# A Mamba scan with an fp8 projection: the chain from xn to Softplus at other slots, and the rounding step as four maxima with an accumulator output

## The diff under test

Three things differ. The slots of the pieces from xn to Softplus, of the D and fp8 additions and of the later pieces are other ones. For chunks after the first, xn is multiplied by 2^20 on its way (in the scale and bias of the normalisation), and ScalarE takes that factor out where it copies xnT and BT; so the exponent bits, with a half bit set for the factor 1.5, already have the size that the rounding needs, and the step is a maximum alone, done for one of four blocks at a time, with a second output, a running maximum that nothing reads. GpSimd's rounding waits for two blocks. The last chunk's store is split into four, one for each block of rows.

```diff
--- before.py
+++ after.py
@@ -27,6 +27,8 @@
 EPS = 1e-5
 FP8_MAX = 448.0
 EXPONENT_HIGH = 0x7F80
+HALF_BIT = 0x0040
+LIFT = 2.0 ** 20
 ROUND = 1.5 * 2.0 ** 20
 FP8_LEAST_NORMAL = 2.0 ** -6
 NCREP = 3
@@ -47,21 +49,21 @@
 STORE_AT = 4
 
 
-PE_AT = {"xnT0": 0, "xnT1": 2, "xnT2": 4, "xnT3": 6, "dbl": 8, "pre0": 17, "pre1": 18, "pre2": 22, "pre3": 23,
-         "BT": 25, "turn0": 30, "turn1": 33, "turn2": 36, "turn3": 39}
-PROJECT_AT = [8, 10, 12, 14]
-D_AT = [38, 44, 49, 57]
-FFN_AT = [20, 26, 34, 35, 41, 42, 46, 47]
-
-ACT_AT = {"xnT0": 2, "xnT1": 4, "xnT2": 6, "xnT3": 8, "dbl": 16,
-          "soft0": 22, "soft1": 23, "soft2": 26, "soft3": 27,
-          "BT": 30, "norm0": 46, "norm1": 49, "norm2": 52, "norm3": 55}
-
-TWO_DECAYS = range(16, 22)
-NO_DECAY = range(22, 28)
-
-DVE_AT = {"power0": 3, "power1": 5, "power2": 7, "power3": 8, "step": 16,
-          "turn0": 33, "turn1": 36, "turn2": 39, "turn3": 42}
+PE_AT = {"xnT0": 0, "xnT1": 1, "xnT2": 5, "xnT3": 6, "dbl": 10, "pre0": 19, "pre1": 20, "pre2": 26, "pre3": 27,
+         "BT": 30, "turn0": 33, "turn1": 36, "turn2": 39, "turn3": 42}
+PROJECT_AT = [10, 12, 14, 16]
+D_AT = [41, 47, 50, 57]
+FFN_AT = [22, 24, 29, 31, 35, 38, 44, 45]
+
+ACT_AT = {"xnT0": 3, "xnT1": 4, "xnT2": 8, "xnT3": 9, "dbl": 19,
+          "soft0": 24, "soft1": 25, "soft2": 29, "soft3": 30,
+          "BT": 34, "norm0": 49, "norm1": 52, "norm2": 55, "norm3": 58}
+
+TWO_DECAYS = range(17, 24)
+NO_DECAY = range(24, 31)
+
+DVE_AT = {"power0": 2, "power1": 3, "power2": 7, "power3": 8, "step0": 11, "step1": 13, "step2": 15, "step3": 17,
+          "turn0": 36, "turn1": 39, "turn2": 42, "turn3": 45}
 
 TAKE_AT = [9, 10, 11, 12]
 
@@ -189,6 +191,7 @@
         ident = sb("ident", [P, P])
         diagD = sb("diagD", [P, NC, P])
         one_r = sb("one_r", [2, 2], F32R)
+        unused = sb("unused", [P, chunks * NC])
         WxT = sb("WxT", [P, NC, 96])
         WdtT = sb("WdtT", [P, D])
         wq = sb("wq", [P, NC, D], BF16)
@@ -323,6 +326,7 @@
         D_added = sem("D_added")
         diagD_ready = sem("diagD_ready")
         stored = sem("stored")
+        last_stored = [sem(f"last_stored{i}") for i in range(NC)]
 
         block = ctx.enter_context(nc.Block())
 
@@ -411,9 +415,12 @@
                         load_crep(step)
 
             for_chunks(sp, body)
-            sp.wait_ge(y_taken, chunks * NC)
-            sp.dma_start(out_dram[chunks - 1], xt[:, (chunks - 1) % NX]).then_inc(stored, 16)
-            sp.wait_ge(stored, 16 * chunks)
+            for i in range(NC):
+                sp.wait_ge(y_taken, (chunks - 1) * NC + i + 1)
+                sp.dma_start(out_dram[chunks - 1][:, i], xt[:, (chunks - 1) % NX, i]).then_inc(last_stored[i], 16)
+            sp.wait_ge(stored, 16 * (chunks - 1))
+            for i in range(NC):
+                sp.wait_ge(last_stored[i], 16)
 
         @block.gpsimd
         def _(pool):
@@ -439,7 +446,7 @@
             def round_up(Q, q, half):
 
                 cs = halves_of[half]
-                pool.wait_ge(step_ready, Q + 1)
+                pool.wait_ge(step_ready, NC * Q + 2 * half + 2)
                 g.tensor_tensor(shift[:, cs], xnT[:, q, cs], xq[:, q, cs], ALU.add).then_inc(shifted, 1)
 
             def round_back(Q, q, half):
@@ -502,7 +509,7 @@
                     bank = take(kind, K, name)
                     wait(act, D_added, (Q - 1) * NC)
                     wait(act, shifted, 2 * (Q - 1))
-                    a.activation(xnT[:, q, i], bank[:, :], ACT.Copy).then_inc(xnT_ready, 1)
+                    a.activation(xnT[:, q, i], bank[:, :], ACT.Copy, scale=1.0 / LIFT if Q else 1.0).then_inc(xnT_ready, 1)
                 elif what == "dbl":
                     bank = take(kind, K, name)
                     wait(act, c_stored, 16 * Q)
@@ -510,7 +517,7 @@
                 elif what == "BT":
                     bank = take(kind, K, name)
                     a.activation(BT[:, q], bank[:, 0:NC * 96].rearrange("p (i m) -> p i m", i=NC)[:, :, BC0:BC0 + NS],
-                                 ACT.Copy).then_inc(BT_ready, 1)
+                                 ACT.Copy, scale=1.0 / LIFT if Q else 1.0).then_inc(BT_ready, 1)
                 elif what == "soft":
                     if i == 0 and kind != "pro":
                         a.preload_act_table_set("softplus")
@@ -767,12 +774,18 @@
                 dve.wait_ge(xnT_ready, NC * Q + i + 1)
                 v.tensor_scalar(xq[:, q, i].bitcast(U16),
                                 bank[:, :].bitcast(U16).rearrange("p (l two) -> p l two", two=2)[:, :, 1],
-                                EXPONENT_HIGH, None, ALU.bitwise_and).then_inc(power_ready, 1)
-
-            def step(Q, q):
-
-                dve.wait_ge(power_ready, NC * Q + NC)
-                v.tensor_scalar(xq[:, q], xq[:, q], FP8_LEAST_NORMAL, ROUND, ALU.max, ALU.mult).then_inc(step_ready, 1)
+                                EXPONENT_HIGH, HALF_BIT, ALU.bitwise_and, ALU.bitwise_or).then_inc(power_ready, 1)
+
+            def whole_step():
+
+                dve.wait_ge(power_ready, NC)
+                v.tensor_scalar(xq[:, 0], xq[:, 0], FP8_LEAST_NORMAL, ROUND, ALU.max, ALU.mult).then_inc(step_ready, NC)
+
+            def step(Q, q, i):
+
+                dve.wait_ge(power_ready, NC * Q + i + 1)
+                v.tensor_scalar(xq[:, q, i], xq[:, q, i], FP8_LEAST_NORMAL * ROUND, None, ALU.max, ALU.max,
+                                accum_out=unused[:, Q * NC + i:Q * NC + i + 1]).then_inc(step_ready, 1)
 
             def take_Y(Q, i):
 
@@ -854,8 +867,8 @@
             link(v.reciprocal(scales[:, 6:7], scales[:, 2:3]))
             link(v.tensor_tensor(scales[:, 4:5], scales[:, 2:3], scales[:, 3:4], ALU.mult))
             link(v.reciprocal(scales[:, 5:6], scales[:, 4:5]))
-            v.tensor_scalar(own_rstd[:, :], own_rstd[:, :], scales[:, 2:3], None, ALU.mult)
-            link(v.tensor_scalar(nmr[:, :], nmr[:, :], scales[:, 2:3], None, ALU.mult))
+            v.tensor_scalar(own_rstd[:, :], own_rstd[:, :], scales[:, 2:3], LIFT, ALU.mult, ALU.mult)
+            link(v.tensor_scalar(nmr[:, :], nmr[:, :], scales[:, 2:3], LIFT, ALU.mult, ALU.mult))
             dve.sem_inc(rstd_scaled, 1)
             v.tensor_scalar(WxT[:, :, :], WxT[:, :, :], scales[:, 6:7], None, ALU.mult).then_inc(Wx_scaled, 1)
             v.tensor_scalar(xnT[:, 0], xnT[:, 0], scales[:, 2:3], None, ALU.mult).then_inc(Wx_scaled, 1)
@@ -882,7 +895,7 @@
                             v.tensor_scalar(xq[:, 0].bitcast(U16), upper_half(xnT[:, 0]), EXPONENT_HIGH, None,
                                             ALU.bitwise_and).then_inc(power_ready, NC)
                         if kind == "first" and slot == 1:
-                            step(0, 0)
+                            whole_step()
                         if kind == "first" and slot == 5:
                             bias_rows()
                         if kind != "last":
@@ -893,7 +906,7 @@
                                 elif what == "power":
                                     power(kind, K, K + 1, 1 - q, i)
                                 else:
-                                    step(K + 1, 1 - q)
+                                    step(K + 1, 1 - q, i)
 
             for_chunks(dve, body)
             for i in range(NC):
```

## What the kernel has to compute

```python
xn = layernorm(u)
x_dbl = xn @ W_x.T                                   # 96 columns: 64 rank, 16 B, 16 C
delta_r, Bm, Cm = split(x_dbl, [64, 80])
delta = softplus(delta_r @ W_dt.T + b_dt)
A_bar = exp(delta[..., None] * -exp(log_A))
b_el  = delta[..., None] * Bm[:, :, None, :] * xn[..., None]
h     = scan(h = A_bar * h + b_el)                   # along the 1024 rows
attn  = einsum("bldn,bln->bld", h, Cm) + xn * D_param
ffn   = fake_quant_fp8(xn) @ fake_quant_fp8(weight).T + bias   # e4m3, one scale for the whole tensor
out   = u + attn + ffn
```

## Where the time went without the edit

| what | value |
|---|---|
| median of 3 runs (lowest to highest) | 996.47 us (996.1 to 999.46) |
| the profiled execution: its time, span of the slowest core | 1001.03 us, 999.2 us |
| busy share of the span: ScalarE, VectorE, TensorE, GpSimd | 91%, 89%, 86%, 70% |
| shares of the chain that ended last: VectorE, TensorE, ScalarE, GpSimd, issue | 31%, 26%, 23%, 11%, 6% |
| a scan without and with state, VectorE, mean | 1204 ns, 1263 ns |
| a decay and a bT on ScalarE, mean | 715 ns, 716 ns |
| store of one chunk of 1,024 KB, issue to landing, median | 8.1 us |
| load of one row of C, 256 KB in SBUF, issue to landing, median | 3.9 us |

### Profiler output for the unedited kernel

One profiled execution on the slowest core, in us unless ns is written; L12 is line 12 of the kernel. 1 busy time (PEld: TensorE's weight loads), 2 busy tenths in 40 slices (PEclk: granted clock), 3 DMA queues, 4 the chain that ended last, 5 costly groups with the idle time before them and its releaser, 6 DMA issues.

```text
span 999.2 us, 17366 instructions; the slowest of 8 cores (988.1 to 999.2 us)
## 1 busy us (share of the span) xinstructions
PE 858.7 (86%) x6236; PEld 727.6 (73%) x6236; DVE 894.3 (89%) x893; ACT 909.7 (91%) x1720; POOL 699.1 (70%) x428
## 2 busy tenths in 40 slices
PE   4778988881589988998998899889999999997997
PEld 3767777771468766876787688778968887886786
DVE  3999999998879989999798899988998899898996
ACT  2989899999699989999999899999989988999992
POOL 0003000000599998999799899989998997999996
PEclk8989999995699999999899999999888888999999
DMA  9997899980013112212312432243134123223422
GB/s 251 321 329 269 281 323 346 343 303 20 18 36 93 44 46 91 91 48 90 87 43 43 95 87 53 44 89 89 45 55 129 44 43 77 53 43 53 96 59 57
DMA packets 40682, 118.13 MB, mean 118 GB/s; under 512 B 5043, under 2 KB 5043, under 8 KB 33430
## 3 DMA queue, kind: packets, MB, share of 16 engines
q1 hardware_dynamic: 40598, 117.04, 41.0%
HBM read 108.37 MB, written 8.65 MB: 117 GB/s over the span
## 4 chain that ended last, share of the span: by engine, by line
DVE 31%; PE 26%; ACT 23%; POOL 11%; issue 6%; SPq 1%; DMA 1%; POOLq 0%; DVEq 0%; ACTq 0%
DVE bT L824 11%; PE BP L1082 10%; ACT avals L538 10%; ACT bT L532 9%; POOL h L464 9%; DVE h L878 8%; PE Y L1040 8%; DVE bT L817 2%; DVE bT L819 2%; DVE bT L818 2%; DVE xt L780 2%; PE M L953 1%; PE Y L1059 1%; PE Y L1049 1%; PE M L938 1%
## 5 line engine op out<-in xcount | busy, mean ns | idle before, releaser
L464 POOL TENSOR_TENSOR h<-h,crep 128x1024 f32<-128x1024 f32 x256 | 604.1, 2376 | 28.0 <-DVE h L878 17.3
L532 ACT ACTIVATE bT<-duT,BT 128x512 f32<-128x512 f32 x512 | 363.1, 716 | 4.6 <-PE BP L1082 4.0
L538 ACT ACTIVATE avals<-delta,Aneg 128x512 f32<-128x512 f32 x512 | 360.6, 715 | 0.1
L1082 PE MATMUL BP<-ident,bT 128*128 128x128 f32 x2048 | 335.6, 290 | 27.4 <-DVE h L878 18.6
L878 DVE TENSOR_TENSOR_SCAN h<-avals,state,BP 128x512 f32<-128x512 f32 x256 | 310.3, 1263 | 32.7 <-PE BP L1082 28.3
L878 DVE TENSOR_TENSOR_SCAN h<-avals,BP 128x512 f32<-128x512 f32 x256 | 295.7, 1204 | 41.4 <-PE BP L1082 39.7
L1040 PE MATMUL Y<-ident,h 128*128 128x128 f32 x2048 | 320.5, 282 | 10.4 <-POOL h L464 10.3
L1082 PEld LDWEIGHTS BP<-ident,bT 128*128 128x128 f32 x2048 | 244.7, 147 | 115.6 <-DVE h L878 53.1
L1040 PEld LDWEIGHTS Y<-ident,h 128*128 128x128 f32 x2048 | 250.9, 145 | 13.0 <-POOL h L464 13.0
L462 POOL COPY state<-h 128x2 f32<-128x2 f32 x128 | 24.9, 195 | 185.9 <-DVE h L878 185.6
L1019 PEld LDWEIGHTS BP<-xt 128*128 128x128 f32 x426 | 55.2, 199 | 42.0 <-ACT xt L549 41.3
(11 more groups left out here) (165 smaller groups left out, 904.8 us busy)
## 6 DMA issues: line engine op xcount, KB each, us to landing
crep<-c_rows SPq DMA_DIRECT2D x128, 256.0 KB, 3.9
h<-in_L_attn_u SPq DMA_DIRECT2D x27, 1024.0 KB, 9.3
avals<-in_L_attn_u SPq DMA_DIRECT2D x26, 1024.0 KB, 9.2
duT<-in_L_attn_u SPq DMA_DIRECT2D x9, 1024.0 KB, 9.6
xt<-in_L_attn_u SPq DMA_DIRECT2D x8, 1024.0 KB, 8.3
out<-xt SPq DMA_DIRECT2D x8, 1024.0 KB, 8.1
delta<-in_L_ffn_weight SPq DMA_DIRECT2D x1, 1024.0 KB
c_rows<-dbl SPq DMA_DIRECT2D x8, 32.0 KB, 7.9
```

The source lines that it names most:

```text
L464: g.tensor_tensor(hn, hn, crep[:, step % NCREP].unsqueeze(1).to_broadcast([P, NC // 2, L]), ALU.mult).then_inc(prod_done, 1)
L532: ins = a.activation(bT[:, s % NB, i], duT[:, q, i], ACT.Copy, scale=BT[:, q, i, n:n + 1])
L538: a.activation(avals[:, (K * NS + n) % NA, c], delta[:, q, c], ACT.Exp, scale=Aneg[:, c, n:n + 1]).then_inc(a_ready, 1)
L1082: last = t.transpose(BP[unit % NBP][:, j * P:(j + 1) * P], bT[:, buffer, j, c * P:(c + 1) * P], ident[:, :])
```

## A guess before measuring

The prediction took VectorE as the engine through which all passes, with TensorE nearly as full. Slots 10 us less, step 3 us more and store 2 us less made 9 us less than 996.5 us: 988 us, between 978 and 998 us.

## On the chip

The kernel now needs 1.6% less time.

| | before | changed |
|---|---|---|
| median (lowest to highest) | 996.9 us (996.1 to 999.46, 4 runs) | 981.01 us (980.03 to 982.78, 4 runs) |
| ratio, 95% interval | | 0.984 [0.982, 0.986] |
| span of the slowest core, profiled | 999.2 us (core 3) | 978.2 us (core 7) |
| busy share: ScalarE, VectorE, TensorE, GpSimd | 91%, 89%, 86%, 70% | 93%, 92%, 86%, 71% |

What follows compares the result with a forecast made beforehand.

Steps and rivals of the forecast that it cites:

- ScalarE waits in the chain of M banks, and that the new slots end most of it: In the chunks, ScalarE stands still 3.9 us a chunk for xnT and dbl; most of this should go.
- only a third to a half of the waits for xnT and dbl, 3.9 us a chunk, lies on the path: In seven chunks, a third to a half of ScalarE's removed waits counts, 1.5 us a chunk: 10 us less.
- one slot more between TensorE's piece and ScalarE's copy does it: For xnT and dbl, the added slot should remove most of ScalarE's 3.9 us of waits a chunk.
- the four blocks of the step cost 3 us: On VectorE, four instructions take 2.7 us against 1.5 us, up to 1.2 us a chunk, partly inside waits: 3 us more.
- the two parts can be added: The slots' 10 us less and the step's 3 us more were summed as separate terms, with the store's 2 us less.
- the split store is worth 2 us: At the kernel's end, 5.9 us follow the last takes of Y; a 256 KB piece lands in some 4 us: 2 us less.
- power, a slot ahead of its copy, might stall VectorE by a scan a chunk: Strongest opposite case, in seven chunks: VectorE loses 1.2 us a chunk, kernel 1011 us; chance of slower by over 0.5%: 0.13.

## Afterwards

### Why the prediction was right in its direction, and where it was too small

The forecast was 988 us and 9 us less than before; measured were 981.0 us and 15.9 us less. TensorE hands its results to ScalarE through two PSUM banks M: the transposed rows xnT, their projection dbl, and the input of the Softplus. The table has ScalarE's waits for these three and the time, both in the six chunks between the first and the last Softplus table load on the slowest core of the profiled execution, and the median time of the whole kernel.

| kernel | waits for the banks M, us | six chunks, us | median, us |
|---|---|---|---|
| changed | 5.7 | 538.0 | 981.0 |
| copies of xnT and dbl one slot earlier | 6.8 | 539.0 | 984.5 |
| blocks of the step all at slot 17 | 8.9 | 541.8 | 984.3 |
| without the accumulator output | 11.6 | 544.0 | 987.0 |
| new step at slot 16, old slots, one last store | 11.8 | 544.5 | 995.8 |
| new slots alone, old step, one last store | 12.3 | 545.5 | 991.6 |
| new step at slots 10 to 16, old slots, one last store | 15.9 | 548.8 | 1005.8 |
| before | 22.5 | 557.8 | 996.9 |
| new slots, but projection and dbl at old ones, old step, one last store | 25.7 | 559.2 | 1007.7 |
| changed, projection and dbl at old slots | 26.1 | 559.3 | 1005.3 |

**The main cause.** ScalarE sets the pace in the chunks, and the change took away most of its waits for the banks M: from 22.5 to 5.7 us in six chunks on the slowest core, while the six chunks became 19.8 us shorter. At full clock a chunk of the changed kernel takes 88.6 to 89.2 us, of which ScalarE works 88.5 to 88.9 us. Over the ten kernels the six chunks lengthen microsecond for microsecond with these waits, within 3 us. As ScalarE's own work is 532 to 534 us in all ten, that much follows almost by itself; what shows the cause is what a single edit did. With the new slots, the old step and one last store, putting the projection and dbl back alone raised the waits from 12.3 to 25.7 us, the six chunks from 545.5 to 559.2 us and the median from 991.6 to 1007.7 us. The last store gave another 2.0 us. What lies outside the six chunks took 440 to 452 us in these ten executions, and these waits do not explain its differences.

**What TensorE's clock adds is not separated.** On one core of the kernel before all six chunks ran at 0.99 to 1.00 of full clock; the waits there were 11.1 us and the six chunks 544.1 us. The slowest core, with four of six below that and two of them at 0.87 and 0.81, took 13.7 us more. So at full clock the change is worth 6 to 9 us in six chunks, by the core compared, and the rest of the 19.8 us stands in chunks at a lower clock; whether the shorter waits keep the clock up was not tried.

**That ScalarE waits in the chain of M banks, and that the new slots end most of it: right.** For xnT and dbl alone the waits fell from 20.4 to 4.7 us in the six chunks of the slowest cores. The part of xnT, 8.7 us there, was only 0.8 us on the core at full clock, so most of it belongs to the chunks with a lower clock; which of the moves ended it was not tried.

**That only a third to a half of the waits for xnT and dbl, 3.9 us a chunk, lies on the path, 10 us in seven chunks, as VectorE is the engine through which all passes: both factors were mis-sized.** All of the waits counted: at full clock the waits for the banks M fell by 8.2 us (11.1 to 2.9 us, one core of each kernel) and the six chunks by 8.9 us (544.1 to 535.2 us). VectorE was busy 82 to 86 us in chunks of 89 to 97 us, and its waits for TensorE's bank BP went down with ScalarE's (13.9 us in two chunks at full clock before, 5.2 us after). But the 3.9 us a chunk were read from the two chunks with the lowest clock; at full clock it was 1.9 us. So the change gave 1.0 to 1.5 us a chunk at full clock, near the 1.5 us that were forecast, but from too large a wait and too small a share: that is luck. On the slowest core it gave 3.3 us a chunk. A table of chunks with each engine's busy time, which the trace of the kernel before gave as well, shows ScalarE at 88.7 of 89.3 us in the best chunk; that was the bound to reckon with.

**That one slot more between TensorE's piece and ScalarE's copy does it: wrong in the cause.** With the copies one slot earlier, the distance of before, the changed kernel still took 984.5 us. With the old step and one last store, the new slots gave 991.6 us, and with the projection and dbl put back to their old place 1007.7 us. A likely reason, worked out from the trace and not run by itself: ScalarE does a slot in 1.23 us (two instructions) and one with two decays in 1.84 us (three). From the end of slot 15 to the copy it was one of these, 1.8 us; now it is 1.23 us and three of them, 6.8 us, while TensorE's last projection moved two slots, some 2.5 us. So ScalarE has about 2.5 us more to do until the bank is full, and 2.5 to 3.0 us is what it waited in the slow chunks. The run with the old place kept the start of the two decays at slot 17, so it puts back a little more than dbl.

**That the four blocks of the step cost 3 us: wrong in sign.** Their price on VectorE was near the estimate, 1.3 us a chunk where up to 1.2 us was said. But VectorE has time left, and what mattered was left out: the old step waited for GpSimd. With 0.67 us at its shortest it took up to 2.55 us before on the slowest core, and 4.72 us with the new slots alone; in the two cases looked at it ended 0.56 us after the end of one of GpSimd's multiplications. The kernel before, VectorE at slot 16 of one chunk:

```profile
743.11 2.37 DVE L775 TENSOR_SCALAR xq<-xq 128x2048 bf16<-128x2048 bf16 x1
```

and GpSimd's run of nine multiplications, which ends at 744.92 us:

```profile
723.97 20.95 POOL L464 TENSOR_TENSOR h<-h,crep 128x1024 f32<-128x1024 f32 x9
```

The profile of before showed this too, as a mean of 1490 ns for a step whose shortest was 667 ns. The form with the accumulator output took 656 to 661 ns in all 28 blocks of the changed kernel. The Trainium skill, "SBUF — State Buffer", section "SBUF: two separate sides", says that VectorE in a mode that uses two ports and GpSimd share a pair of ports, which whichever starts first holds for its whole instruction. The trace agrees, with 260 to 2234 ns for a plain maximum of 512 and 656 to 661 ns for the one with the accumulator. That the latter leaves that mode is inferred from these durations. Without the accumulator output, and all else as changed, the kernel took 987.0 us instead of 981.0 us. With the new slots, the new form and the spreading together are worth 8.6 us: 991.6 us less 2.0 us for the store against 981.0 us.

**That the two parts can be added: they could not.** The new form alone, where the old step stood, gave 995.8 us, no change, for ScalarE still waited for dbl; the slots alone gave 991.6 us, 6.8 us less than the kernel before, for the held step then kept back the Softplus input (10.5 us of waits). Each uncovered the other's wait.

**That the split store is worth 2 us: right in size, by two misses that cancel.** The chain's row at 991.90 us held two of the four takes of Y; the fourth ended at 994.62 us, so the tail was 4.6 us and not 5.9 us. And a piece of 256 KB landed in 2.1 us, not in some 4 us as the loads of C do, so the tail became 2.6 us.

**That power, a slot ahead of its copy, might stall VectorE by a scan a chunk: it did not.** VectorE waited 4.1 us there, eight times, 0.8 us at the longest, and had the time.

### What to carry to other kernels

When engines share a pipeline and all look nearly full, lay one stretch of it after the other in a table: the engine whose busy time equals the shortest stretch is the bound, and each of its waits counts in full, whatever the chain's shares say. Look at the granted clock of a stretch before reading waits from it: here the two chunks with the lowest clock gave twice the waits of those at full clock. Give the bound engine work of its own just ahead of each result that it must collect. A VectorE instruction whose duration varies beside a busy GpSimd can be worth putting into a form with a constant duration, even a slower one; here the new step gave some 5 us with the new slots and nothing with the old, so such parts have to be tried together.

### What the runs showed of the hardware

A plain maximum or a two-operation tensor_scalar in bf16 on VectorE is held while GpSimd multiplies, and not always only until the multiplication at hand ends: a step of 0.67 us took 4.72 us and, in the run with the new slots but dbl's, up to 5.60 us, beside multiplications of some 2.37 us each. An output that nothing reads made the same maximum slower when free (658 ns and 80 ns against 260 ns) and the kernel some 5 us faster.
